# A two-layer graph network kernel: node phase warmed, residual loaded tile by tile, selection in PSUM and ahead of the product

## The edit

- Window row numbers and equality lie in PSUM, in the unused fourth quarter of each weight buffer wps. An equality for group g + 1 waits until the weights of group g are done.
- `scale` of the next group runs ahead of `multiply`; with it `node_stats` (layer 0, j = 1) runs ahead of `multiply`, `indices` behind it. S has four buffers, not two.
- The residual X1 is loaded tile by tile on SyncE's queue in layer 0, one load in each quad; before, ScalarE's queue loaded all of it at the head of the second block, with z1 and zeros for the rest of the second accumulator. z1 is loaded in the first block now, and those zeros only in the branch for other edge lists.
- The first four groups' indices are copied at the end of the first block.
- 24 matmuls run on TensorE ahead of its first node tile; the vector weights of the first layer's node phase are loaded from ScalarE's queue (that part is not in the cut below).

```diff
-        eq = sb("eq", [P, 2, CHUNKS, WIN])
-        S = sb("S", [P, 2, CHUNKS, 4, WIN])
+        eq_first = sb("eq_first", [P, CHUNKS, WIN])
+        S = sb("S", [P, QUAD, CHUNKS, 4, WIN])
...
+                    keep_clock(WARM)
...
+                    dve.wait_ge(big_in, 80)
+                    for j in range(QUAD):
+                        dve.tensor_copy(idx[:, j, :], src_sb[:, j * CHUNKS:(j + 1) * CHUNKS]).then_inc(first_idx, 1)
...
-                    rolled(sp, NBATCH // 2, batches, tail=2)
+                    batches(0)
+                    sp.wait_ge(zf_out, 16)
+                    sp.dma_start(z1[:, :], z_flat[0:NTILE * TR].rearrange("(t p) -> p t", p=TR)).then_inc(z1_in, 16)
+                    with sp.Fori(1, NBATCH // 2) as i:
+                        batches(i)
...
+            def win_ps(b):
+                return wps[b][:, CHUNKS, 0:WIN]
+
+            def eq_ps(b):
+                return wps[b][:, CHUNKS, WIN:(1 + CHUNKS) * WIN].rearrange("p (c w) -> p c w", c=CHUNKS)
...
+                            def load_x1(t):
+
+                                wait_for(sp, x1_in, 16 * t)
+                                sp.dma_start(x1_tile(t), xs[tile_rows(t), :]).then_inc(x1_in, 16)
...
+                                if n == 0 and within(i + 2 - LAG, 0, NTILE):
+                                    load_x1(i + 2 - LAG)
...
-                                        last = aggregate_matmul(L, aps[b][k * WIN:(k + 1) * WIN, 0:width], S[:, b, c, k, :], Pr[:, b, c, :],
+                                        last = aggregate_matmul(L, aps[b][k * WIN:(k + 1) * WIN, 0:width], S[:, j, c, k, :], Pr[:, b, c, :],
...
-                        act.dma_start(z1[:, :], z_flat[0:TAIL0].rearrange("(t p) -> p t", p=TR)).then_inc(z1_in, 16)
-                        act.dma_start(X1[:, :].rearrange("p (t f) -> p t f", f=F), xs[0:TAIL0, :].rearrange("(t p) f -> p t f", p=TR)).then_inc(x1_in, 16)
-                        for h in range(2):
-                            rest = (ROWS - TAIL0) // 3
-                            act.dma_start(acc[1][h, TAIL0:ROWS, :].rearrange("(p k) f -> p k f", k=3),
-                                          zero[0:rest, :].unsqueeze(1).broadcast_to([rest, 3, F])).then_inc(sums_zero1, 16)
...
-                            def select(i, j):
-
-                                g = QUAD * i + j
+                            def is_row(out_ap, row, g):
+                                return dve.tensor_tensor(out_ap, row.unsqueeze(1).broadcast_to([P, CHUNKS, WIN]),
+                                                         meta_sb[:, bass.ds(g * CHUNKS, CHUNKS), 0:1].broadcast_to([P, CHUNKS, WIN]), ALU.is_equal).then_inc(e.eq_done, 1)
+
+                            def scaled(g, j, eq):
+                                dve.wait_ge(e.eq_done, g + 1)
+                                shape = [P, CHUNKS, 4, WIN]
+                                dve.tensor_tensor(S[:, j, :, :, :], eq.unsqueeze(2).broadcast_to(shape),
+                                                  meta_sb[:, bass.ds(g * CHUNKS, CHUNKS), 1:5].unsqueeze(3).broadcast_to(shape), ALU.mult).then_inc(e.S_done, 1)
+
+                            def select(g, j):
+
+                                dve.wait_ge(e.w_ps, g)
                                 wait_for(dve, e.S_done, g - 1)
-                                dve.tensor_tensor(eq[:, j % 2, :, :], win[:, :].unsqueeze(1).broadcast_to([P, CHUNKS, WIN]),
-                                                  meta_sb[:, bass.ds(g * CHUNKS, CHUNKS), 0:1].broadcast_to([P, CHUNKS, WIN]), ALU.is_equal).then_inc(e.eq_done, 1)
+                                is_row(eq_ps(1 - j % 2), win_ps(1 - j % 2), g)
 
                             def scale(g, j):
 
-                                dve.wait_ge(e.eq_done, g + 1)
-                                wait_for(dve, e.agg_ps, g - 1)
-                                shape = [P, CHUNKS, 4, WIN]
-                                dve.tensor_tensor(S[:, j % 2, :, :, :], eq[:, j % 2, :, :].unsqueeze(2).broadcast_to(shape),
-                                                  meta_sb[:, bass.ds(g * CHUNKS, CHUNKS), 1:5].unsqueeze(3).broadcast_to(shape), ALU.mult).then_inc(e.S_done, 1)
+                                wait_for(dve, e.agg_ps, g - 2)
+                                scaled(g, j, eq_ps(1 - j % 2))
...
+                                    if h == 0:
+                                        dve.wait_ge(x1_in, 16 * (t + 1))
...
-                                    select(i + (j + 1) // QUAD, (j + 1) % QUAD)
+                                    select(g + 1, (j + 1) % QUAD)
                                     if n == 0 and j == 0 and within(t - 2, 0, NTILE):
                                         node_skip(t - 2)
                                     if now and j == 1:
                                         add_half(t, 1)
                                     if node and j >= 2:
                                         node_rstd(t, 4 * j - 7)
-                                    multiply(i, j)
+                                    scale(g + 1, (j + 1) % QUAD)
                                     if node and j == 1:
                                         node_stats(t)
                                     if node and j >= 2:
                                         node_rstd(t, 4 * j - 6)
-                                    if within(g + QUAD, 0, NSUP):
-                                        indices(g + QUAD, j)
+                                    multiply(i, j)
                                     if node and j == 1:
                                         node_moments(t)
                                     if node and j >= 2:
                                         node_rstd(t, 4 * j - 5)
-                                    scale(g + 1, (j + 1) % QUAD)
+                                    if within(g + QUAD, 0, NSUP):
+                                        indices(g + QUAD, j)
...
-                                select(0, 0)
-                                scale(0, 0)
+                                if n == 0:
+                                    for b in range(2):
+                                        dve.tensor_copy(win_ps(b), win[:, :]).then_inc(win_copied, 1)
+                                    dve.wait_ge(win_copied, 2)
+                                is_row(eq_first[:, :, :], win[:, :], 0)
+                                scaled(0, 0, eq_first[:, :, :])
```

More of the change, by code:

```diff
@@ L52 @@
 HEAD = LAG + 2
+WARM = 24
 NEWTON_SCALE = (1.0, 2.0, 16.0, 8192.0)
@@ L146, in gnn_kernel @@
         z_sb = sb("z_sb", [P, NT])
+        z1 = sb("z1", [TR, NTILE])
         ident = sb("ident", [P, P])
@@ L216, in gnn_kernel @@
         zf_out = sem("zf_out")
+        z1_in = sem("z1_in")
+        first_idx = sem("first_idx")
         def keep_clock(count):
@@ L229, in gnn_kernel, with load_scalar_weights, load_vector_weights @@
         NODE_LOADS, OUTPUT_LOADS = 8, 7
-        def load_node_weights(eng, n, w_in):
-            a0, b0, a1, b1, _, _ = node_and_output_weights(n)
+        def load_scalar_weights(eng, n, w_in):
+            a0, b0 = node_and_output_weights(n)[0:2]
             eng.dma_start(ra[n][:, 0:S0], a0).then_inc(w_in, 16)
             eng.dma_start(ra[n][:, S0:2 * S0], b0).then_inc(w_in, 16)
+        def load_vector_weights(eng, n, w_in):
+            a1, b1 = node_and_output_weights(n)[2:4]
             for c in range(3):
@@ L332, in sync_setup, with scalar_setup @@
                 def sync_setup(sp):
-                    sp.wait_ge(zeroed, 1)
-                    load_node_weights(sp, 0, w_in[0])
+                    load_scalar_weights(sp, 0, w_in[0])
+                def scalar_setup(act):
+                    act.wait_ge(zeroed, 1)
+                    load_vector_weights(act, 0, w_in[0])
                 def sync_next(sp):
@@ L342, in sync_next @@
                     sp.wait_ge(zeroed, 7)
-                    load_node_weights(sp, 1, w_in[1])
+                    load_scalar_weights(sp, 1, w_in[1])
+                    load_vector_weights(sp, 1, w_in[1])
                     load_output_weights(sp, 1, u_in[1])
@@ L470, in first_phase @@
                                "vector_early": radial_weight_parts, "vector_late": vector_late,
-                               "sync": sync_setup, "sync_next": sync_next, "sync_end": sync_end, "gpsimd_end": gpsimd_end})
+                               "scalar": scalar_setup, "sync": sync_setup, "sync_next": sync_next, "sync_end": sync_end, "gpsimd_end": gpsimd_end})
         def node_phase(X, beside):
@@ L540, in _ @@
                     sp.wait_ge(xs_out, 16 * NBATCH)
-                    sp.wait_ge(zf_out, 16)
+                    sp.wait_ge(z1_in, 16)
                     beside["sync_end"](sp)
@@ L696, in table_row @@
                         act.activation(rows2[:, b, r, :], o, ACT.Copy, scale=z_sb[:, bass.ds(t, 1)]).then_inc(row_done, 1)
+                    beside["scalar"](act)
                     std(0)
```

(26 more changed lines are left out.)

## What the kernel has to compute

```python
h = jnp.maximum(_layernorm(x, axis=-1), 0.0)
x = x + _L0_gnn_ref(h, node_vec1, src, dst, edge_attr_4, edge_attr_12, ...)
h = jnp.maximum(_layernorm(x, axis=-1), 0.0)
x = x + _L1_gnn_ref(h, src, dst, edge_attr_64, edge_attr_4, ...)
```

```python
w = h @ W_fc2 / np.sqrt(RN)                    # layer 0; layer 1: w = edge_query @ tp_weight
m0a = w0 * e0 * y0                             # e0, e1: gathered rows; y0, y1: edge_attr
m1a = (w1 * e0)[:, :, None] * y1[:, None, :]
ns = jax.ops.segment_sum(mid_s, edge_dst, num_segments=N) * inv
o0, o1 = _fctp_scalar_attr(ns, nv, z, W_l2_0, W_l2_1)
```

## Where the time went without the edit

| quantity | value |
|---|---|
| device time, median of 3 runs | 2408.53 us (2405.12 to 2410.95) |
| the profiled execution's own time | 2391.7 us |
| its span in the profile | 2390.1 us |
| TensorE busy, share of the span | 87% |
| VectorE busy | 64% |
| ScalarE busy | 53% |
| GpSimd busy | 69% |
| chain of waits that ended last: TensorE | 80% |
| 300 to 600 us of the span (layer 0): TensorE busy | 264.49 us |
| 1800 to 2350 us (layer 1): TensorE busy | 505.67 us |

### Profiler output for the unedited kernel

The page is one execution under the profiler, slowest core; times in us unless marked ns, Lnnn a source line. Parts: engine busy times, 40 slices in busy tenths (PEclk is TensorE's granted clock), DMA queues, the critical chain, the costliest instruction groups (busy, mean ns, idle before and its releaser), DMA issues.

```text
span 2390.1 us, 76057 instructions
## 1 busy us (share of the span) xinstructions
PE 2080.9 (87%) x20252; PEld 1492.0 (62%) x20252; DVE 1522.1 (64%) x5133; ACT 1263.0 (53%) x6585; POOL 1659.0 (69%) x1719
## 2 busy tenths in 40 slices
PE   6956888888888888888886999999999999999997
PEld 5745666666666666666664666666666666666665
DVE  4324776677777777777674666666666666666664
ACT  3414455555555555555552555555555555555554
POOL 3124777777777777777772777777777777777773
PEclk9988999999999999999996999999999999999998
DMA  7463444444444444444442344444444444444442
GB/s 175 160 155 87 116 121 124 113 121 124 123 124 124 124 120 121 122 121 121 117 120 60 97 109 104 106 103 106 108 108 107 108 107 105 104 104 106 108 106 71
DMA packets 268830, 272.26 MB, mean 114 GB/s; under 512 B 88529, under 2 KB 230986, under 8 KB 268656
## 3 DMA queue, kind: packets, MB, share of 16 engines
q0 software_dynamic: 82976, 147.77, 25.4%
q1 hardware_dynamic: 159268, 111.55, 16.5%
q10 hardware_dynamic: 26539, 12.40, 2.0%
HBM read 219.47 MB, written 52.05 MB: 114 GB/s over the span
## 4 chain that ended last, share of the span: by engine, by line
PE 80%; issue 10%; ACTq 1%; DMA 1%; ACT 0%; DVE 0%; SPq 0%; POOL 0%; POOLq 0%; DVEq 0%
PE aps L804 28%; PE wps L784 15%; PE wps L782 11%; PE tps L824 8%; PE tps L1094 6%; PE hps L777 3%; PE tps L825 2%; PE tps L1096 2%; PE aps L1120 1%; PE tps L1098 1%; ACTq L1374 1%; PE aps L1119 1%; DMA split_d<-rad_p 0%; PE aps L1110 0%; DMA accin<-acc 0%
## 5 line engine op out<-in xcount | busy, mean ns | idle before, releaser
L1017 POOL DMA_INDIRECT G<-table,idx x1662 | 1622.0, 976 | 594.2 <-issue 457.0
L804 PE MATMUL aps<-Pr,S 128*32 128x160 f32 (+1 forms) x13296 | 712.3, 337 | 133.1 <-issue 125.5
L804 PEld LDWEIGHTS aps<-Pr,S 128*32 128x32 f32 x13296 | 445.5, 110 | 319.1 <-issue 256.7
L791 DVE TENSOR_TENSOR Pr<-wps,G 128x288 f32<-128x288 f32 x1385 | 550.1, 446 | 0.0
L793 DVE TENSOR_TENSOR Pr<-wps,G 128x384 f32<-128x384 f32 x554 | 306.2, 553 | 374.0 <-PE wps L784 237.4
L784 PE MATMUL wps<-tp_sb,query 64*128 64x224 f32 x1662 | 391.3, 369 | 0.0
L1233 ACT ACTIVATE agg_sb<-aps 128x64 f32<-128x64 f32 x554 | 121.9, 220 | 430.9 <-PE aps L804 427.1
L1401 DVE TENSOR_TENSOR S<-eq,meta_sb 128x384 f32<-128x384 f32 x554 | 307.4, 555 | 41.9 <-PE aps L804 31.8
L784 PEld LDWEIGHTS wps<-tp_sb,query 64*128 64x128 f32 x1662 | 291.5, 188 | 62.4 <-issue 46.2
L809 ACT ACTIVATE agg_sb<-aps 32x32 f32<-32x32 f32 x1662 | 312.9, 188 | 19.4
L782 PE MATMUL wps<-fc_sb,hid 100*128 100x192 f32 x1662 | 319.6, 328 | 0.0
(11 more groups left out here) (138 smaller groups left out, 1790.8 us busy)
## 6 DMA issues: line engine op xcount, KB each, us to landing
query<-query_t SPq DMA_DIRECT2D x139, 192.0 KB
G<-table,idx POOLq DMA_INDIRECT x1662
rad<-split_d SPq DMA_DIRECT2D x417, 54.0 KB
accin<-acc SPq DMA_DIRECT2D x138, 113.8 KB
acc<-sums SPq DMA_DIRECT2D x554, 20.0 KB
acc<-zero POOLq DMA_DIRECT2D x20, 400.0 KB, 3.6
acc<-zero ACTq DMA_DIRECT2D x69, 113.8 KB
split_d<-rad_p SPq DMA_DIRECT2D x70, 108.0 KB
```

Source lines behind the costliest of these rows:

```text
L791: return dve.tensor_tensor(out_p[:, :, col:col + 3 * V1].rearrange("p c (d v) -> p c d v", d=3), w[:, :, w_col:w_col + V1].unsqueeze(2).br ...
L804: return nc.tensor.matmul(out_ap, s_ap, p_ap[:, cols], start=start, stop=stop, tile_position=tile)
L1017: pool.indirect_dma_start(out=G[:, j, c, :], out_offset=None, in_=table[n][:, :], in_offset=bass.IndirectOffsetOnAxis(ap=idx[:, j, c:c + 1 ...
```

## On the chip

The edit cost 5.8% of the run time.

The kernel after takes 2547.02 us (median of 4 runs, 2535.53 to 2561.37) against 2409.74 us before (4 runs, 2405.12 to 2451.17): ratio 1.0579, 95% interval 1.0505 to 1.0654. It is slower by some 137 us, and lies above the range that was given. The profiled executions differ by more, 2559.4 against 2390.1 us of span.

The account below looks back on a forecast made before the run. The prediction took a closed loop of landed tile, product, aggregation, projection, stores and next load as the bound, not the busiest engine. 2408 + 60 (layer 0) + 32 (layer 1) - 30 (second block's start) = 2470 us, range 2375 to 2505.

Parts of the forecast that it names:

- That a closed loop is the bound: In both layers, landed tile, product, aggregation, projection, four stores and next load set the quad of about 15.5 us.
- What the pieces add by themselves: Per quad: layer 0 about 0.9 us (0.48 `scale`, 0.25 `node_stats`, up to 0.35 residual's load), layer 1 about 0.48.
- The step that failed: Whole kernel: the summing of the terms, 2408 + 60 (layer 0) + 32 (layer 1) - 30 (second block's start) = 2470 us.
- The start of the second block: Loads that ScalarE issues there, from 152.70 to 184.20, go away; some 28 us saved as the edges' loads start at once.
- The 2 us put for warming and earlier weights: The 24 early matmuls and the earlier weight loads were to save perhaps 2 us more.
- The rival that was named: GpSimd's gathers pace the quads; equality in PSUM frees them: about 15.2 us a quad, near 2340 us; faster had 0.25.
- The rival's premise: In the layers, GpSimd's gathers pace the quads, slowed by VectorE's traffic in SBUF.

Follow-up runs that it names:

- run 3: No run label: "run" is a verb here; the two best kernels execute 3 unused matmuls a quad of layer 0, at 2350.8 and 2351.9 us.

## Review

### Why the direction was right and the size wrong

The main cause: the change put more work into the closed loop that sets the length of a quad (`scale` and `node_stats` between a landed tile of sums and the next aggregation, the residual's load between the stores and the next load of sums), and TensorE idled so much longer in each quad of layer 0 that its granted clock fell from 0.99 to 0.83. A quad of layer 0 went from 15.49 to 18.26 us. With TensorE kept busy by unused matmuls, and nothing else changed, the clock was 1.00, the quad 16.30 us, and the kernel took 2436.8 us in place of 2547.0.

- **That a closed loop is the bound** (landed tile, product, aggregation, projection, four stores, next load) was right for the changed kernel. Moving one load of 0.4 us within one queue, out of this loop, with the selection in its old place, took it from 2504.8 to 2363.1 us; moving `select` and `scale` ahead of the wait for the tile, and `node_stats` behind the product, took it from 2547.0 to 2464.4 us. For the kernel before it is not shown as plainly, since GpSimd had no time to spare there either (see the rival below). But the loop had little to spare: in layer 1 the product came 0.42 us later behind the landed tile, and the quad grew by 0.43 us.
- **What the pieces add by themselves** was about right. For layer 1 the forecast was 0.48 us a quad, and 0.43 was measured (15.40 to 15.83). For layer 0 it was about 0.9 us for selection, statistics and the residual's load together (0.48, 0.25 and up to 0.35), and 0.85 was measured with the clock held. In detail: selection and statistics alone 0.64 us where 0.73 were put; the residual's load alone 0.56 us where up to 0.35 was put, since a load behind the stores delays the next by the step of the queue (0.62 us from its row to the next), not by its row's duration. The two do not add up fully, and why was not found.
- **The step that failed** is the sum: it held the matmuls of the loop at their durations of before. TensorE's wait ahead of the aggregation (1.49 us) was priced at its own length alone; the change made it 2.58 us, the matmuls behind it ran at half clock (projection 2.50 + 0.90 us against 1.35 + 0.54), and since these stand in the same loop, they lengthened it again. That is 1.95 us in each quad of layer 0 (18.26 less 16.31 with the clock held in both layers), about 125 us over some 64 quads, and no term stood for it. The kernel with its clock held (2436.8 us) is 33 us below the forecast of 2470 us, which knew no loss of clock; the loss of clock costs 110 us, and the rest of the sum was 33 us too high. Set against the kernel before with the same unused matmuls (2398.8 us, some 9 below the 2408 that the sum began with), the profiled execution shows that layer 0 took 52 us more where 60 were put, layer 1 took 22 more where 32 were put, and the layers' first product came 34 us earlier where 30 were put.
- **The clock is lost at once, not in proportion.** The residual's load alone gave a quad of 17.67 us at 0.83, the selection alone 17.67 us at 0.86, both 18.26 us at 0.83. So taking the load out alone was worth nothing (2544.5 us), and taking both out 178 us (2368.7 us). Taking the selection out alone was worth 42 us (2504.8, in its old place) or 83 us (2464.4, ahead of the wait for the tile), of which layer 1, with its clock at 1.00 either way, accounts for some 26 and 36 us (0.39 and 0.53 us in each of 67 quads). The loss comes in whole stretches: in the kernel after, between 300 and 1150 us, 20 of 46 quads ran at full clock throughout and took 16.27 us on average, as with the clock held; the other 26 took 19.80 us. The Trainium skill's page "TensorE: Matmul & The Clock Gate", section "HAM oscillation — how this bites in real kernels", tells of a kernel whose wait for data throttles the clock anew in every round of its loop; the traces here agree in kind, by the 0.83 to 0.89 in layer 0 of every kernel with a longer loop there and no unused matmuls, though not in every round (26 of the 46 quads above). They add that the wait and the slow matmuls feed each other where both lie in one loop.
- **The start of the second block** was right: about 28 us were put, and 30.6 were measured (first matmul of the layers at 166.39 in place of 196.94). With the selection in its old place and the residual's load ahead of the stores, this gain is nearly all that is left of the change: the profiled executions differ by 34 us (2356.2 against 2390.1 us of span), 29 of them up to the layers' first product. That kernel's median is 2363.1 us.
- **The 2 us put for warming and earlier weights** did not show: the one pair of kernels that differs by the 24 matmuls alone took 2356.2 us with them and 2360.9 us without, on two chips.
- **The rival that was named,** GpSimd's gathers as the pace, freed by the selection in PSUM, fails in its outcome: the gathers did get faster, and the kernel did not. Their rows on the page before and after:

```profile
L1017 POOL DMA_INDIRECT G<-table,idx x1662 | 1622.0, 976 | 594.2 <-issue 457.0
```

```profile
L1064 POOL DMA_INDIRECT G<-table,idx x1662 | 1574.4, 947 | 805.9 <-issue 422.6
```

A gather takes 947 ns in place of 976, 48 us in all, and GpSimd idles 212 us more. The Trainium skill's page "SBUF — State Buffer", section "Who interferes with whom", says that a VectorE instruction with two inputs in SBUF contends with a GpSimd instruction that reads SBUF; the traces agree. Before, 192 of the 1662 gathers took over 1.0 us, and 146 of these began while an instruction of the selection ran; after, 29 took as long, and none of them began so.

The rival's premise holds better than the prediction allowed, though. GpSimd's waits in layer 1 of the kernel before (1500 to 2250 us; us in total, times, longest us):

```profile
POOL G L1017 <- issue: 161.4, 530, 0.3
POOL G L1017 <- DVE idx L1413: 16.8, 55, 0.3
```

Each gather starts 0.30 to 0.31 us behind the end of the one before, never later, and twelve of them, at 0.979 + 0.305 us, make 15.41 us: the length of the quad. So GpSimd had no time to spare. Yet in that stretch every product starts 5.6 us or more behind the end of its last gather, so none of them waits for one, and VectorE waits for the landed tile instead; why gathers and loop keep the same step is not shown. The selection in PSUM shortened the gathers alone (12 x (0.947 + 0.305) = 15.02 us a quad), and that could not help once the loop was longer.

- **Left open:** why the new order costs more in SBUF than in PSUM (2614.8 against 2544.5 us with the residual's load moved; 16.63 against 16.31 us a quad with the clock held). The clock explains part of it, as layer 1 was at 0.97 in SBUF. What bounds a quad near 15.5 us when selection and load are both out of the loop is answered in part. With the selection in its old place and 3 unused matmuls, no gap between two gathers of layer 0 is over 0.32 us, and 12 x (0.974 + 0.305) = 15.35 us is the quad's 15.36; products start as little as 1.7 us behind the end of their last gather, and from 600 to 1150 us, in some 36 quads, the profile names a gather 33 times as what ended a wait of VectorE. There the gathers set the pace. With the selection in PSUM and ahead of the wait, the gathers take 0.947 us, 8% of the gaps are over 0.4 us, and halving the unused matmuls left the quad at 15.51 us; there it stays open.

The best two kernels measured are the one with `select` and `scale` ahead of the wait for the tile, and the one with the selection in its old place; both load the residual ahead of the stores and run 3 unused matmuls a quad in layer 0. They took 2350.8 us (ratio to before 0.966, 0.960 to 0.971) and 2351.9 us (0.966, 0.961 to 0.972).

### What to carry to other kernels

Before moving work, find the loop that closes over DMA and several engines, check whether an engine beside it runs without a gap, and ask of each moved instruction, DMA issues too, whether it lands between two links of it; work that must be done can often run while the loop waits, ahead of the wait instead of behind it. If TensorE's matmuls are a link of that loop, a longer wait is not only its own length: price the matmuls behind it at half clock as well. Where the wait can't be shortened, unused matmuls that fit in it hold the clock (110 us here), but where they don't fit they set the pace themselves (16.3 us a quad of layer 1 in place of 15.8).

### What the runs showed of the hardware that was not expected

- Idle times of TensorE that differ by little went with different clocks. In layer 0 the longest idle time ahead of an aggregation had a median over the quads of 1.27 us in the kernel before (clock 0.99), of 1.68 and 1.73 us in two kernels with the load behind the stores (0.83 with the selection in its old place, 0.89 with it ahead of the wait), and of 1.99 us in the kernel after (0.83). Within such a kernel, quads at full and at half clock lie side by side.
- A granted clock of 1.00 can be the lack of a record. With the 24 matmuls at the very start the profile shows 0.55 for the first 140 us, without them 1.00; yet TensorE is busy throughout from 60 to 120 us in both, with 63 to 66 matmuls in each 20 us, and a 128x128 matmul takes 0.42 us in both, where layer 1 shows 0.33 us for that shape at full clock. In the kernels without the 24 matmuls the first clock record stands at 157 to 165 us. So the node phase seems to run at the lower level with or without them, and no run shows that they cost or gained anything.
- A DMA issue costs the queue behind it more than its row shows: the residual's load has a row of 0.39 us, and the next issue starts 0.62 us after it.
